# Two quantized 3x3 convolutions on eight cores: the second chunk of every fourth image is nested in both directions

**Trace summary.** One profiled execution on the slowest core, in us unless ns is written; L12 is line 12 of the kernel. 1 busy time (PEld: TensorE's weight loads), 2 busy tenths in 40 slices (PEclk: granted clock), 3 DMA queues, 4 the chain that ended last, 5 costly groups with the idle time before them and its releaser, 6 DMA issues.

```text
span 591.7 us, 10888 instructions; the slowest of 8 cores (588.7 to 591.7 us)
## 1 busy us (share of the span) xinstructions
PE 397.0 (67%) x4314; PEld 303.6 (51%) x4314; DVE 507.8 (86%) x836; ACT 277.3 (47%) x382; POOL 280.8 (47%) x268
## 2 busy tenths in 40 slices
PE   0000000000599999999999999999999998898610
PEld 0000000000268878777887877788788666565400
DVE  1199998777979999999999999999999977787475
ACT  0000000000047566675757666575766476676445
POOL 4000000000069999999999999999999500000000
PEclk9999999999999999999999999999999999999965
DMA  8999999999805999999999984000000399999998
GB/s 243 336 330 343 335 345 340 341 338 339 277 1 203 244 323 329 342 317 311 328 312 323 324 304 137 1 2 1 1 2 2 59 281 330 339 340 332 339 331 303
DMA packets 18482, 148.34 MB, mean 251 GB/s; under 512 B 2176, under 2 KB 3712, under 8 KB 8064
## 3 DMA queue, kind: packets, MB, share of 16 engines
q1 hardware_dynamic: 17568, 146.26, 74.8%
q10 hardware_dynamic: 864, 1.39, 0.9%
HBM read 113.92 MB, written 33.72 MB: 250 GB/s over the span
## 4 chain that ended last, share of the span: by engine, by line
PE 58%; DMA 22%; DVE 14%; ACT 3%; issue 1%; POOL 0%; ACTq 0%; DVEq 0%
PE psum L524 22%; PE psum L476 15%; DMA ring<-x 11%; DVE ring L711 9%; PE psum L474 8%; PE psum L558 7%; DMA ring<-y_spill 7%; DMA ring<-gamma_rows 4%; PE psum L506 4%; ACT ring L649 2%; PE psum L512 2%; PE psum L456 1%; ACT q L640 1%; DVE taps_and_x L917 1%; DVE q L777 0%
## 5 line engine op out<-in xcount | busy, mean ns | idle before, releaser
L415 POOL TENSOR_TENSOR ring<-ring 128x392 f32<-128x392 f32 (+1 forms) x128 | 183.1, 1430 | 28.8 <-ACT ring L618 25.2
L591 ACT ACTIVATE q<-ring,numbers 128x1680 uint16<-128x1680 f32 (+1 forms) x62 | 106.4, 1717 | 120.0 <-DVE numbers L754 120.0
L524 PE MATMUL psum<-q,taps_and_x 128*128 128x196 f16 x1512 | 153.6, 249 | 0.1
L396 POOL TENSOR_TENSOR ring<-q 128x420 f16<-128x420 f16 (+1 forms) x65 | 59.6, 918 | 160.9 <-DVE q L777 160.9
L524 PEld LDWEIGHTS psum<-q,taps_and_x 128*128 128x128 f16 x1512 | 132.9, 96 | 0.3 <-DVE by_image L785 0.3
L792 DVE BATCH_NORM_STATS2 ring<-ring 128x6 f32<-128x392 f32 x252 | 129.2, 551 | 0.1
L785 DVE CUSTOM_DVE_ANT_1 ring<-psum,ring 128x784 f32<-128x784 f32 x128 | 122.4, 956 | 2.6 <-POOL ring L415 2.5
L711 DVE TENSOR_REDUCE ring<-ring 128x1 f32<-128x3136 f32 x29 | 97.8, 3413 | 14.7 <-DMA ring<-x 14.7
L613 ACT COPY ring<-psum 128x392 f32<-128x392 f32 x128 | 62.2, 486 | 102.5 <-PE psum L476 99.2
L456 PE MATMUL psum<-w_t 128*128 128x384 f16 x92 | 18.8, 347 | 110.8 <-DVE ring L748 110.4
L476 PE MATMUL psum<-u,taps_and_x 128*128 128x392 f16 x256 | 85.3, 333 | 0.2 <-DVE u L766 0.2
(11 more groups left out here) (105 smaller groups left out, 309.2 us busy)
## 6 DMA issues: line engine op xcount, KB each, us to landing
ring<-x SPq DMA_DIRECT2D x46, 1568.0 KB, 35.9
y_spill<-ring SPq DMA_DIRECT2D x17, 1568.0 KB, 16.5
ring<-y_spill SPq DMA_DIRECT2D x15, 1568.0 KB, 25.2
ring<-x SPq DMA_DIRECT2D x12, 392.0 KB, 24.3
ring<-x_own SPq DMA_DIRECT2D x3, 1568.0 KB, 40.2
out<-ring SPq DMA_DIRECT2D x12, 392.0 KB, 4.7
ring<-y_spill SPq DMA_DIRECT2D x2, 784.0 KB, 8.0
ring<-w ACTq DMA_DIRECT2D x2, 576.0 KB, 21.4
```

The source lines that it names most:

```text
L415: nc.gpsimd.tensor_tensor(here[:, 0:2 * rows].rearrange("p (r k) n -> p r k n", k=2), here[:, 2:4].rearrange("p (r k) n -> p r k n", r=1). ...
L524: mm = pe.matmul(bank, w1_t[:, ODD_ROW * row + 5 * k + weight, :], rows(c, row + 2 * k)[:, :, AT_COL[at_col]:AT_COL[at_col] + W2], start=( ...
L591: nc.scalar.activation(pixels(p, lo, hi), pixels_in(p, lo, hi), ACT.Identity, bias=v("raised"), scale=v("x_steps")).then_inc(q_ready, 1)
```

**Starting point.**

| | us |
|---|---|
| median of 3 runs | 596.62 |
| lowest, highest | 596.36, 597.71 |
| the profiled execution | 593.48 |
| its span (slowest core, core 3) | 591.7 |
| spans of the 8 cores | 588.7 to 591.7 |
| first convolution in that span | about 165 to 400 |

**Computes.**

```python
# x: (32, 128, 56, 56) f32, w1 and w2: (128, 128, 3, 3)
def _quant_ste(x, bits):                 # one scale for the whole tensor
    n = float(2 ** (bits - 1) - 1)
    s = jnp.max(jnp.abs(x)) + 1e-12
    xq = jnp.round(x / s * n) / n * s
    return x + jax.lax.stop_gradient(xq - x)

def _qconv(x, w):                        # stride 1, padding 1
    return conv(_quant_ste(x, 8), _quant_ste(w, 8))

identity = x
out = relu(_bn(_qconv(x, w1), gamma1, beta1))     # batch statistics
out = _bn(_qconv(out, w2), gamma2, beta2)
return relu(out + identity)
```

**Change tried.** Chunk 1 of the images p = 2, 6, 10, ..., 30 joins the list of nested chunks, 8 chunks more. Such a chunk computes its odd rows as it does its even ones. GpSimd makes the odd-row column sums of chunk 1 right after those of chunk 0, in the image before. TensorE and ScalarE read the list, so their code is unchanged.

```diff
-NESTED = [(p, c) for p in range(1, B) for c in (0, 2) if (p, c) != (B - 1, 2)]
+NESTED = [(p, c) for p in range(1, B) for c in (0, 1, 2)
+          if (p, c) != (B - 1, 2) and (c != 1 or p % 4 == 2)]
...
                     add_cols(p + 1, h, 0, PAIRS // 2 + 1)
-                    if (p + 1, c - 1) in NESTED:
-                        add_cols_odd(p + 1, c - 1)
+                    for quarter in (c - 1, c):
+                        if (p + 1, quarter) in NESTED:
+                            add_cols_odd(p + 1, quarter)
```

**Effect.** The edit cost 0.54% of the run time.

| | before | after |
|---|---|---|
| median, us | 597.16 (4 runs) | 600.84 (4 runs, 600.24 to 601.31) |
| ratio to before | | 1.0054, 95% interval 1.0037 to 1.0071 |
| the profiled execution, us | 593.48 | 601.31 |
| its span, us | 591.7 | 599.5 |

The change makes the kernel about 0.5% slower, 3.2 us by the ratio and 3.7 us between the medians. (Before's four runs include the three of the table ahead. That table lets the first convolution end near 400 us. The trace of before has its last matmuls near 469 us; the 165 us at its start stand.)

The account below looks back on a forecast made before the run. TensorE, issuing without a gap, was taken to bound the first convolution. A 0.54 us stall, net 0.37 us for each of eight images, adds 3.0 us: 596.6 + 3.0 = 599.6 us; predicted 599.5, range 595.8 to 602.3.

Parts of the forecast that it names:

- TensorE's saving: First convolution: a newly nested chunk saves TensorE 0.17 us of matmuls in each of eight images, 1.4 us in all.
- The additional addition of odd rows: GpSimd, one image early: one more odd-row addition of 0.58 us, nearly absorbed by gaps before its sums.
- The size of the stall: TensorE in each of eight images: 1.15 - 0.78 + 0.17 = 0.54 us, a net 0.37 us.
- 1.15 us late: GpSimd's third-chunk sum: the doubled sum begins about 0.3 us later and takes 0.81 us more.
- 0.78 us of slack: Between the combine's end near 256.79 and TensorE writing the bank two chunks on at 257.57.
- What TensorE waits for: First convolution: VectorE's combine follows the late GpSimd sum, so TensorE should stall 0.54 us at the bank two chunks on.
- the 0.36 us: VectorE's combine starts 0.36 us behind the end of a nested GpSimd sum, taken as a wait for it.
- The prediction's rival: The 0.36 us is VectorE's own backlog, delay stays within slack: 595.3 us; faster by over 0.2% had chance 0.13.

**Why the prediction was right, and where a step of it was not.**

**Main cause.** The change is 0.5% slower because GpSimd's sum of the newly nested chunk grows from 1.05 to 1.86 us, which makes its next nested sum, that of the third chunk, 1.02 us late. VectorE's addition of rows for the next image cannot end before that sum does, and TensorE waits 0.55 us for its result. With only that doubled sum put back to one row (the columns' part of those odd rows is then left out of the result), the kernel took 592.1 us beside 592.8 before (ratio 0.9989), where the whole change has 1.0054. The doubled sum alone is thus worth 0.65% of the time, about 3.9 us.

**TensorE's saving: right.** The prediction took 0.17 us less of matmuls in each of eight images, 1.4 us in all. A newly nested chunk took 2.272 us for 2.446, so 1.39 us in all. With the sum put back, what remained was this saving less 0.67 us of stalls in and behind image 6, and 0.7 us was measured.

**The additional addition of odd rows is nearly absorbed: right.** Without it (the second chunk then used the odd-row sums of the first) the ratio was 1.0055, that of the change. The first convolution became 0.4 us shorter.

**The size of the stall: right, in part by luck.** It was put at 0.54 us in each of eight images. The trace has 0.53 to 0.56 behind seven of them. This gives a net 0.38 us an image (image 10 takes 9.79 us for 9.41), forecast as 0.37. But two terms of its sum, 1.15 us late less 0.78 us of slack, were both too large, by 0.13 and 0.14 us, and the two errors cancel. The third chunk's sum came 1.02 us late, and the wait that counted had 0.64 us of slack. The 0.78 us were those of another wait, and by the rows of before even that slack was 0.72 us, as the combine at 255.89 with 0.96 us ends at 256.85 and not at 256.79. They were also read at the first chunk's sum and not at the third's, where the same 0.36 and 0.72 us stand.

**What TensorE waits for: wrong.** The prediction read the 0.36 us between the end of a nested sum and the start of VectorE's combine as the combine waiting for the sum, and had TensorE wait for the banks that the third chunk's combine frees. In fact VectorE's 16-bit addition of rows stands between the two. It takes 0.56 us where GpSimd is idle. Where a GpSimd instruction that began earlier still runs, it does not get on, and here its record stretches from 0.84 to 1.41 us, ending 0.44 us behind the late sum. (Two kernels in which the combine did wait for the sum had it start 0.12 and 0.14 us behind, not 0.36.) TensorE waits for its result, at the first matmul of the next image, one step ahead of the banks. The Trainium skill describes this in "SBUF — State Buffer", section "SBUF: two separate sides": a VectorE instruction with two inputs in SBUF and a GpSimd instruction that reads SBUF compete for one shared pair of ports, and whichever starts first has it for its whole instruction. The trace agrees: whether the two overlapped by 0.29 us or by 0.97, the addition ended 0.43 to 0.44 us behind GpSimd's instruction, 60 times of 63 in the first convolution. Where GpSimd's sum was split in two, it ran between the halves and took 0.58 us.

**Why the sum came out right all the same.** Apart from the two terms above, the bank wait was there too, and ended at almost the same time. After the change the combine of the third chunk, which had stood behind the held-up addition, ends at 313.84 us of the trace and TensorE reaches the banks at 313.90. Two further kernels took the wait for the row addition away (the late sum in two instructions; the addition moved ahead of the statistics). Both were slower than the changed kernel, ratios 1.0092 and 1.0085, because TensorE then stalled 0.77 and 0.65 us for the banks. I had expected both to be about 4 us faster than the change. But they also pushed the end of the sum itself later, by 0.45 and 0.34 us against TensorE's matmuls. Less this, both leave a bank wait of about 0.3 us, an estimate; no run took the first wait away and left the sum where it was. Both waits hang on the same late sum: with the doubled sum put back to one row, TensorE waited for neither behind seven of the eight changed images.

**What was not forecast.** Images 6 and 7 lose 1.16 us together where one stall of 0.55 was expected. There VectorE computes single numbers, and such an instruction took 0.84 us for 0.14 as it met GpSimd. The prediction had no term for it. That these instructions make the additional loss is likely and not shown, as no kernel ran without them. The prediction's rival, the 0.36 us as VectorE's own backlog and TensorE keeping its 1.4 us, had the better reading of the 0.36 us: another VectorE instruction stands there. But that instruction cannot end before the sum, so the delay is passed on, and 1.02 us was more than the slack of 0.64.

**What to carry to other kernels.**

Where two engines are nearly full, work moved from the one to the other is to be priced by how late the other then delivers and how much slack there is: here 1.02 us late against 0.64 us of slack, for 0.17 us saved. Compare the lengths of one instruction's records: where they differ and each ends a fixed time behind another engine's instruction, the record holds a wait that no list of waits shows. And before taking a wait away, look for the next one behind it, and for what happens to the late result itself: here both kernels without the first wait had that result later still, and lost.

**What the runs showed of the hardware.**

- VectorE's fp16 addition of 128x812 elements took 0.56 us with GpSimd idle. Held up by a GpSimd instruction it ended 0.43 to 0.44 us behind that instruction's end, with a record of 0.58 to 1.41 us (1.95 us once, with the addition moved ahead of the statistics). Statistics and combine, which have at most one input in SBUF, kept their 0.55 and 0.95 to 0.97 us beside the same GpSimd work.
- Size is no protection: an instruction of VectorE on one element a partition took 0.84 us for 0.14.
- Between two back-to-back GpSimd instructions VectorE's waiting addition got in (0.58 us in the kernel with the split sum); GpSimd's next one then came later. Two single-row sums took 2.33 us so, for 2 x 1.05.
- The same hold-up is seen on GpSimd: single-row sums have a mean of 1209 ns after the change and 1046 before.
